# The first unit's output tiles made by ScalarE and GpSimd instead of VectorE, with a new order of work on four engines

**Trace summary.** One profiled execution on the slowest core, in us unless ns is written; L12 is line 12 of the kernel. 1 busy time (PEld: TensorE's weight loads), 2 busy tenths in 40 slices (PEclk: granted clock), 3 DMA queues, 4 the chain that ended last, 5 costly groups with the idle time before them and its releaser, 6 DMA issues.

```text
span 61.3 us, 1349 instructions; the slowest of 8 cores (60.8 to 61.3 us)
## 1 busy us (share of the span) xinstructions
PE 55.4 (90%) x441; PEld 42.8 (70%) x441; DVE 47.0 (77%) x127; ACT 42.8 (70%) x98; POOL 37.2 (61%) x80
## 2 busy tenths in 40 slices
PE   1999599999999999999999999979999999989700
PEld 0323389888976689989659798746588999968300
DVE  1054089999989998896988899894797787999920
ACT  2614349658698959799588969999844499997300
POOL 5204022006489999295399958768987888868600
PEclk9999999999999999999999999999999999999996
DMA  0595438678400000000000000000000000000692
GB/s 0 193 159 163 170 116 299 90 234 264 133 29 0 0 0 0 0 5 0 16 0 5 0 0 0 0 0 0 0 0 11 0 0 0 0 0 0 247 349 88
DMA packets 2470, 3.94 MB, mean 64 GB/s; under 512 B 416, under 2 KB 800, under 8 KB 2464
## 3 DMA queue, kind: packets, MB, share of 16 engines
q1 hardware_dynamic: 2320, 3.87, 21.8%
q10 hardware_dynamic: 144, 0.00, 0.1%
HBM read 2.82 MB, written 1.05 MB: 63 GB/s over the span
## 4 chain that ended last, share of the span: by engine, by line
PE 64%; DVE 9%; ACT 9%; DMA 9%; issue 2%; SPq 1%
PE bank L953 42%; DMA wq_sb<-in_wq 9%; PE bank L1083 4%; PE bank L975 3%; PE bank L1104 3%; PE bank L1133 3%; DVE tern_p L748 3%; PE bank L1141 3%; ACT L554 2%; ACT qT L573 2%; PE bank L1119 2%; ACT xn L544 2%; DVE negmax L793 2%; PE bank L1129 1%; DVE amax L847 1%
## 5 line engine op out<-in xcount | busy, mean ns | idle before, releaser
L668 DVE BATCH_NORM_STATS2 st<-x 128x6 f32<-128x512 f32 x10 | 7.0, 699 | 4.2 <-DMA x<-in_x 4.1
L369 POOL TENSOR_TENSOR rstd<-var,mhalf 128x2 f32<-128x2 f32 (+1 forms) x10 | 6.5, 651 | 0.8
L339 POOL TENSOR_TENSOR rstd<-var,mhalf 128x2 f32<-128x2 f32 x4 | 2.8, 711 | 6.3 <-DVE var L680 6.2
L396 POOL TENSOR_TENSOR sums<-x 128x256 f32<-128x256 f32 (+1 forms) x10 | 6.0, 619 | 0.6 <-DVE x L830 0.4
L959 PE MATMUL bank<-warm 128*128 128x512 bf16 x11 | 4.7, 613 | 1.2 <-DVE warm L672 1.2
L953 PE MATMUL bank<-v_hi,pT_hi 128*128 128x256 f16 x20 | 5.5, 273 | 0.0
L953 PE MATMUL bank<-v_lo,pT_hi 128*128 128x256 f16 x20 | 5.5, 273 | 0.0
L953 PE MATMUL bank<-v_hi,pT_lo 128*128 128x256 f16 x20 | 5.5, 273 | 0.0
L388 POOL TENSOR_TENSOR xv<-x,late_sb 128x512 f32<-128x512 f32 x4 | 5.4, 1381 | 0.0
L530 ACT ACTIVATE prob<-bank,ebias,exp_scale 128x128 f32<-128x128 f32 (+3 forms) x8 | 4.8, 611 | 0.0
L953 PE MATMUL bank<-xT_hi,q_hi 128*128 128x128 f16 (+3 forms) x16 | 4.7, 299 | 0.0
(11 more groups left out here) (138 smaller groups left out, 170.4 us busy)
## 6 DMA issues: line engine op xcount, KB each, us to landing
x<-in_x SPq DMA_DIRECT2D x4, 256.0 KB, 4.3
out_y<-yout SPq DMA_DIRECT2D x3, 256.0 KB, 2.4
wk_sb<-in_wk SPq DMA_DIRECT2D x1, 256.0 KB, 4.3
wq_sb<-in_wq SPq DMA_DIRECT2D x1, 256.0 KB, 5.5
wvT_sb<-in_wvT SPq DMA_DIRECT2D x1, 256.0 KB, 2.8
wfT_sb<-in_wffnT SPq DMA_DIRECT2D x1, 256.0 KB, 7.3
late_sb<-in_late SPq DMA_DIRECT2D x1, 256.0 KB, 7.8
ctx_sb<-in_ctx_kv SPq DMA_DIRECT2D x2, 128.0 KB, 6.7
```

The costliest lines, as they stand in the source:

```text
L369: link(nc.gpsimd.tensor_tensor(rstd[k][u][:], var[k][u][:], mhalf[:, 0:n], ALU.pow))
L396: nc.gpsimd.tensor_tensor(sums[b][:, span(u), j, :], x3[b][:, span(u), 0:P], x3[b][:, span(u), P:2 * P], op).then_inc(sums_ready[u], 1)
L668: return nc.vector.bn_stats(dst.rearrange("p i s -> p (i s)"), src[:, first:first + 2, :].rearrange("p i c -> p c i"))
```

**Timings so far.**

| what | value |
|---|---|
| time, median of 3 runs (range) | 63.69 us (63.37 to 64.03) |
| the profiled execution's own time | 64.2 us |
| its span on the slowest core | 61.3 us |
| spans of all cores | 60.8 to 61.3 us |
| TensorE busy | 55.4 us, 90% |
| VectorE busy | 47.0 us, 77% |
| ScalarE busy | 42.8 us, 70% |
| GpSimd busy | 37.2 us, 61% |
| granted clock of the cores, mean | 0.986 to 1.000 |

**Computes.**

```python
x = x + attention(layernorm(x), Wq, bq, Wk, bk, Wv, bv)     # causal, one head, softmax
n = layernorm(x); h = einsum('bth,bfh->btf', n, ctx)
x = x + einsum('btf,bfh->bth', gelu(h) * h, ctx)            # 64 context rows
n = layernorm(x)
xh = n @ H                                                   # orthonormal Hadamard, 256 x 256
scale = max(|xh|, per row) / 7
xq = clip(round(xh / scale), -8, 7) * scale
ws = mean(|W|, per output)
wq = ternary(W / ws) * ws                                    # thresholds 0.5 and -0.5
x = x + xq @ wq.T
```

**Patch.** For unit 0 the single VectorE operation for each tile is replaced by two: ScalarE copies the product, scaled by `qs`, out of PSUM into a new tile `scaled`, and GpSimd adds x to it. VectorE keeps the output tiles of the other four units (six tiles). The same change gives the lists of steps on GpSimd, ScalarE, VectorE and TensorE a new order in many places: near the end, and in the part in which the second sequence's projections meet the first one's attention.

```diff
+        scaled = per_unit("scaled", lambda n: [P, n, C], F32)
...
@@ gpsimd
+            def output_rows(u):
+
+                b = UNITS[u][0]
+                for j, i in enumerate(tiles_of(u)):
+                    pool.wait_ge(scaled_ready[u], j + 1)
+                    nc.gpsimd.tensor_tensor(yout[b][:, i, :], scaled[u][:, j, :], x3[b][:, i, :], ALU.add)\
+                        .then_inc(y_ready[u], 1)
...
             input_with_bias(1, 0)
+            ternary_weights()
             input_with_bias(1, 1)
+            ternary_levels()
+            unit_rstd(1, 0)
             value_lo(0)
-            ternary_weights()
-            unit_rstd(1, 0)
             value_lo(1)
-            ternary_levels()
...
+            output_step(1)
             unit_rstd(2, 2)
-            output_step(1)
+            output_step(2)
             unit_rstd(2, 3)
-            output_step(2)
+            output_step(3)
+            output_rows(0)
             unit_rstd(2, 4)
-            output_step(3)
             output_step(4)
@@ scalar
+            def output_taken(u):
+                act.wait_ge(y_psum, u + 1)
+                act.wait_ge(qs_ready, u + 1)
+                for j in range(UNITS[u][2]):
+                    nc.scalar.activation(scaled[u][:, j, :], place_a(u)[:, j * C:(j + 1) * C], ACT.Copy,
+                                         scale=qs[u][:, j:j + 1]).then_inc(scaled_ready[u], 1)
...
             exps(0, 3)
-            prob_hi(0, 1)
-            value_full(1, 0)
+            weight_levels()
             value_hi(1, 0)
             query_hi(1, 0)
+            value_full(1, 0)
             query_hi(1, 1)
...
             rounding(2)
             quantised_taken(1)
+            quantised_taken(2)
+            output_taken(0)
             rounding(3)
-            quantised_taken(2)
             rounding(4)
             quantised_taken(3)
             quantised_taken(4)
@@ vector
             ternary_scale()
-            ternary_step(0)
+            weight_scale()
             input_lo(1, 0)
             maximum(0, 3)
             prob_lo(0, 0)
-            weight_scale()
             output_scale(0, 0)
+            ternary_step(0)
+            ternary_step(1)
             input_lo(1, 1)
+            attended(0, 0)
             prob_lo(0, 1)
             output_scale(0, 1)
-            ternary_step(1)
-            attended(0, 0)
             query_lo(1, 0)
+            attended(0, 1)
             query_lo(1, 1)
-            attended(0, 1)
...
+            crossed_stats(3)
             quant_scale(3)
-            crossed_stats(3)
             quant_scale(4)
             crossed_stats(4)
-            output_rows(0)
             output_rows(1)
@@ tensor
             quant_transposes(1)
+            quant_transposes(2)
             hadamard(4)
-            quant_transposes(2)
             ternary(1)
+            ternary(2)
             quant_transposes(3)
-            ternary(2)
             quant_transposes(4)
```

More of the change, by code:

```diff
@@ L248, in build @@
         uT2_psum, uT2_ready, had_psum = (sem(n) for n in ("uT2_psum", "uT2_ready", "had_psum"))
-        shift1_ready, xn1_ready, sums_ready, ffn_taken_ready, y_ready = (
+        shift1_ready, xn1_ready, sums_ready, scaled_ready, y_ready = (
             [sem(f"{n}_{u}") for u in range(NU)] for n in (
-                "shift1_ready", "xn1_ready", "sums_ready", "ffn_taken_ready", "y_ready"))
+                "shift1_ready", "xn1_ready", "sums_ready", "scaled_ready", "y_ready"))
         qinv_ready, qc_ready, qs_ready, round_ready, qT_psum, qT_ready = (
@@ L412, in _ @@
             constants()
+            input_rstd(0, 0, ())
             constants_for_scores()
-            input_rstd(0, 0, ())
             input_rstd(0, 1, ())
@@ L589, in _ @@
             weights_abs()
+            value_hi(0, 1)
             normalise_input(1, 0)
-            value_hi(0, 1)
             exp_bias(0, 0)
@@ L594, in _ @@
             exps(0, 0)
+            exps(0, 1)
+            input_hi(1, 0)
             normalise_input(1, 2)
-            input_hi(1, 0)
             normalise_input(1, 3)
-            exps(0, 1)
             prob_hi(0, 0)
+            prob_hi(0, 1)
             exp_bias(0, 1)
@@ L603, in _ @@
             exps(0, 3)
-            prob_hi(0, 1)
-            value_full(1, 0)
+            weight_levels()
             value_hi(1, 0)
             query_hi(1, 0)
+            value_full(1, 0)
             query_hi(1, 1)
             prob_hi(0, 2)
-            value_hi(1, 1)
             value_full(1, 1)
             prob_hi(0, 3)
-            weight_levels()
+            value_hi(1, 1)
             exp_bias(1, 0)
@@ L623, in _ @@
             prob_hi(1, 2)
+            normalised_taken(0)
             prob_hi(1, 3)
-            normalised_taken(0)
             gelu(0)
@@ L635, in _ @@
             gelu(2)
+            gelu(3)
             normalised_taken(4)
             sums_taken(0)
-            gelu(3)
             gelu(4)
@@ L887, in _ @@
             prob_lo(0, 0)
-            weight_scale()
             output_scale(0, 0)
+            ternary_step(0)
+            ternary_step(1)
             input_lo(1, 1)
+            attended(0, 0)
             prob_lo(0, 1)
             output_scale(0, 1)
-            ternary_step(1)
-            attended(0, 0)
             query_lo(1, 0)
+            attended(0, 1)
             query_lo(1, 1)
-            attended(0, 1)
             attended_stats(0)
+            prob_lo(0, 2)
             maximum(1, 0)
-            prob_lo(0, 2)
             maximum(1, 1)
@@ L903, in _ @@
             prob_lo(0, 3)
+            maximum(1, 3)
             output_scale(1, 0)
-            maximum(1, 3)
+            prob_lo(1, 0)
             attended(0, 2)
-            prob_lo(1, 0)
             prob_lo(1, 1)
@@ L926, in _ @@
             cross_attended(1)
+            gated(3)
             crossed_stats(1)
             cross_attended(2)
-            gated(3)
             gated(4)
@@ L1189, in _ @@
             combined_weights(0, 0)
+            combined_weights(1, 0)
+            weights_sums()
             combined_weights(0, 1)
-            weights_sums()
-            combined_weights(1, 0)
             combined_weights(1, 1)
@@ L1208, in _ @@
             scores(0, 2)
+            input_transposes(1, 0)
             ternary_sums()
-            input_transposes(1, 0)
             input_transposes(1, 1)
@@ L1215, in _ @@
             input_transposes(1, 2)
+            prob_transposes(0, 1)
             input_transposes(1, 3)
             value(1, 0)
-            prob_transposes(0, 1)
             query(1, 1)
@@ L1222, in _ @@
             query_by_low_weights(1, 1)
-            prob_transposes(0, 2)
             query_of_low_input(1, 0)
             query_of_low_input(1, 1)
-            value(1, 1)
+            prob_transposes(0, 2)
             attend(0, 1)
             prob_transposes(0, 3)
+            value(1, 1)
             scores(1, 0)
@@ L1238, in _ @@
             prob_transposes(1, 2)
+            normalised_transposes(0)
             attend(1, 1)
             prob_transposes(1, 3)
-            normalised_transposes(0)
             attend(1, 2)
@@ L1251, in _ @@
             gated_context(1)
+            context_scores(3)
             normalised_transposes(4)
-            context_scores(3)
             sums_transposes(0)
```

**Outcome.** Change in run time: +1.4%.

The changed kernel is slower. Over six runs of each on the same chips its median is 65.53 us against 64.42 us before; the ratio is 1.0136, 95% interval 1.0071 to 1.0202. In some executions some of the cores run longer at a lower granted clock, and the ratios leave those executions out, which is why the ratio is not simply one median over the other.

What follows compares the result with a forecast made beforehand. The end was taken as one chain over VectorE, ScalarE and TensorE, hanging on ScalarE. Plus 0.7 us at the end and minus 0.3 plus 0.1 us in the middle gave 64.2 us, range 63.1 to 65.0.

Steps and rivals of the forecast that it cites:

- The path that sets the end is the last product and the last tile.: Last 10 us: ScalarE's last copy (56.90 us) releases last product and tile (58.16 us); taking 0.8 us off VectorE alone saves nothing.
- GpSimd's two additions fall before the last factor is needed.: At the end, on GpSimd: the two added additions were taken to come early enough; no time was counted for them.
- ScalarE's copies delay the last copy of quantised values by 0.7 us.: At the end: two copies (1.02 us) ahead of units 3 and 4's roundings, partly absorbed by ScalarE's wait; plus 0.7 us.
- The middle gains 0.2 us.: Second sequence's inputs: moving the first ternary step removes TensorE's 0.31 us wait, a similar one returns; minus 0.3 plus 0.1 us.

**Why the prediction was wrong.**

The prediction was 64.2 us from 63.69 us, 0.8% slower; measured were 65.53 us against 64.42 us, and the ratio is 1.4% slower (0.7 to 2.0%). The time lay outside the range of 63.1 to 65.0 us. Of the 1.33 us between forecast and measurement 0.73 us are the kernel before itself, which came out at 64.42 us over six runs, where the three runs known had 63.69 us; the other 0.6 us are the loss, 1.1 us by these medians where 0.5 us was forecast. The direction was right, in part by luck: what cost the time is not the step that was priced. All times below count from the start of ScalarE's rounding of unit 2 and are medians of the 8 cores, where nothing else is said.

**The main cause.** The kernel ends with five stores, 1.05 MB for each core, issued in the order of the units. They fill the DMA engines (busy share 0.91 to 1.09, about 350 GB/s) for three microseconds, so the span ends about 5.1 us after the first of them is issued, in the kernel before as in the changed one. The change makes unit 0's tiles wait for two additions on GpSimd (1.41 us), and these start only at 3.3 us, behind GpSimd's factor for unit 3. So the first store is issued at 4.73 us instead of 3.34 us, and the end moves from 8.49 to 9.83 us. ScalarE's two copies were done at 3.0 us, and with them left out the first store still went at 4.73 us; with the additions left out it went at 3.02 us. That the stores set the end is shown by two runs that differ in the stores alone: with the additions left out the end is at 8.56 us, and with the same kernel's five stores held back until ScalarE's last copy (the first to 4.91 us) it is at 10.13 us, though the last tile ends at 6.12 us in both. The runs move the first stores together; none parts the first one from those behind it. By the Trainium skill ("DMA: Bandwidth & Descriptors", section "Specifications") the HBM limit of a core is about 358 GB/s, half of what a stack gives; the full stretches ahead of a burst's last one, 340 to 385 GB/s here, lie around it.

**Step: The path that sets the end is the last product and the last tile.** This step failed first. It was read from the chain of waits, which ends with an engine's last instruction. In the kernel before the last tile ended 58.26 us from the start of the span on core 0 and the span at 61.2 us, and the DMA engines had been full since 57 us. The sum has no term for the stores; it put them at nothing without a reason, and the runs showed in its place a first store issued 1.39 us later and an end 1.34 us later.

**Step: "GpSimd's two additions fall before the last factor is needed."** This term was put at nothing, and that was wrong as well. In the kernel before, the last factor was ready at 57.88 us and the last product came at about 58.13 us from the start of the span on the slowest core: a quarter of a microsecond of room for 1.41 us of work. In the changed kernel VectorE waited 0.63 to 0.67 us for the factor on all cores, and the last tile ended 1.11 us later than before (6.80 instead of 5.69 us), where 0.7 us was forecast. This is the second cost: with the first store early and the factor left late, the end was at 9.35 us (9.10 to 10.16; 9.2 on the five cores without a transfer of instructions among their stores) against 8.56 us with neither late. The two costs overlap and do not add up. The Trainium skill ("GPSIMD Engine Reference", section "3.1 Elementwise — side-by-side cycle accounting") has GpSimd 1.96 times slower than VectorE for an addition of 2048 float32 elements in each partition. Here, with 256 elements, an addition took 0.70 us where VectorE made product and addition in one operation of 0.41 us, 1.7 times; size and operation differ, so this is near the page's figure and no test of it.

**Step: ScalarE's copies delay the last copy of quantised values by 0.7 us.** The direction was right, the size was not: it ended at 4.84 us against 4.43 us, so 0.4 us. The two copies took 0.83 us, not the 1.02 us of two roundings. With them left out it still ended at 4.79 us, as the new order on TensorE puts the last unit's Hadamard product behind unit 2's rounding, and the last rounding then waits for VectorE's maximum. With that Hadamard product put back and the copies kept it ended at 4.85 us: either reason alone gives the same delay. With the old order on TensorE and VectorE throughout and the new split and list ends it ended at 5.38 us, 0.95 us later than before, and the end of the span was still that of the changed kernel (9.73 us). So this path did not set the end.

**Step: The middle gains 0.2 us.** Right: from the first product of the query weights to unit 2's rounding it took 45.24 us instead of 45.43 us, though the cores of one profile spread by 0.4 us. What the prediction did not see is that the new order also brings VectorE to its output tiles 0.9 us later (3.35 instead of 2.44 us), which in the kernel with the new order and no split delays the first store to 4.24 us and the end to 9.31 us. The times do not show it: there the ratio was 1.0032 (0.9971 to 1.0093). With the split and the ends of two lists alone it was 1.03 (1.02 to 1.04), with the end at 9.73 us. So the split is enough for the whole loss, and the order alone moves the end by less.

What stays open: whether the 16 KB transfers of instructions among the stores cause the late ends of the cores that have them (three with an early store and a late factor, three with the additions last), and what the kernel gains if the additions come last, as its times vary too much (65.14 to 67.66 us).

**What to carry to other kernels.**

Where a kernel ends with stores, work out their burst first (bytes over the rate that the DMA engines reach in the trace) and ask which issue starts it: if they stay full to the end, the start of the burst sets the end, and the last tile has a little room. In this kernel the end was about the later of 5.0 us after the first issue and 2.4 us after the last tile. Stores issued from one queue in a fixed order pass a delay of the first to the others, so a slower route over two engines should not carry the tiles that go out first. And before work moves to an engine that is idle 40% of the time, find what stands behind the new work in that engine's list and how much earlier than needed it is ready; here it was 0.25 us for 1.41 us of work.

**What the runs showed of the hardware.**

- The tail of this kernel is regular to a few hundredths of a microsecond: from unit 2's rounding to the end of the last tile it took 5.69 or 5.70 us on all 8 cores before, and 6.79 to 6.83 us after. The stores and the loads vary by tenths: the first product of the query weights began between 6.88 and 7.30 us before and between 7.04 and 7.91 us after, and the end came 4.90 to 5.49 us after the first store's issue. Spans of different executions should be compared from a point behind the loads.
- A chain of waits that ends with an engine's last instruction hides the stores behind it: 2.6 to 3.4 us lay between the last tile and the end of the span in the two kernels.
- A DMA transfer of instructions (16 KB, 1.2 to 2.4 us long) can fall among a kernel's last stores. It did on 6 of the 80 profiled cores, and those are the six that ended latest in their two profiles: 9.8 to 10.2 us after unit 2's rounding where the other five ended at 9.1 to 9.5, and 10.8 to 11.5 us where the rest ended at 9.1 to 9.6. On one of them the DMA engines had a busy share of 0.06 for a microsecond with a store outstanding. That the transfer is the cause is not shown.
